# Cross-attention on eight cores: value products placed between key scores, first queries copied on chip

**Profile.** How to read it: one execution, slowest core, us unless ns; L and a number is a source line. 1 busy time by engine, 2 the same in 40 slices (tenths; PEclk the granted TensorE clock), 3 DMA queues, 4 the chain that set the end, 5 groups by cost and what they waited for, 6 DMA issues and landing times.

```text
span 520.4 us, 10528 instructions; the slowest of 8 cores (515.1 to 520.4 us)
## 1 busy us (share of the span) xinstructions
PE 479.3 (92%) x4468; PEld 424.2 (82%) x4468; DVE 368.7 (71%) x402; ACT 201.5 (39%) x390; POOL 68.7 (13%) x45
## 2 busy tenths in 40 slices
PE   0893799999989999999999999999999999999992
PEld 0792588898969889898979898998889798988771
DVE  2522268778766787878787677878787778779686
ACT  4431124335633333335643334345533343343332
POOL 4301000003330000003330000004410000020001
PEclk9998679999979999999999999999999999999997
DMA  7975244074711817074714734174807662525301
GB/s 210 234 201 106 96 82 98 2 172 114 176 41 39 224 46 170 3 170 114 175 46 99 201 71 107 37 158 107 203 3 155 183 134 46 120 59 121 80 1 35
DMA packets 22206, 57.79 MB, mean 111 GB/s; under 512 B 11080, under 2 KB 11208, under 8 KB 21904
## 3 DMA queue, kind: packets, MB, share of 16 engines
q1 hardware_dynamic: 22160, 57.12, 46.5%
HBM read 18.28 MB, written 0.46 MB: 36 GB/s over the span
## 4 chain that ended last, share of the span: by engine, by line
PE 78%; DVE 8%; DMA 7%; issue 3%; SPq 2%; ACT 1%; POOL 0%; ACTq 0%; DVEq 0%; POOLq 0%
PE ps_keys L403 14%; PE ps_rows L383 8%; PE ps_o L420 7%; PE ps_v L363 6%; PE ps_k L341 5%; PE ps_v L364 5%; PE ps_v L365 5%; PE ps_k L342 4%; PE ps_k L343 4%; DMA kk_sb<-k_hi_sb 4%; PE ps_v L341 3%; PE ps_k L363 3%; DMA raw_sb<-ctxT 3%; PE ps_k L364 3%; PE ps_k L365 3%
## 5 line engine op out<-in xcount | busy, mean ns | idle before, releaser
L820 DVE TENSOR_REDUCE m_raw_sb<-ps_rows 112x1 f32<-112x1500 f32 x64 | 110.1, 1721 | 95.3 <-PE ps_rows L383 95.3
L832 DVE TENSOR_REDUCE p_sum_sb<-p_ring_sb 125x112 f32<-125x1344 f32 x63 | 160.2, 2543 | 0.0
L678 ACT ACTIVATE p_ring_sb<-ps_keys 125x448 f32<-125x448 f32 x192 | 97.7, 544 | 68.0 <-PE ps_keys L403 68.0
L403 PEld LDWEIGHTS ps_keys<-qt_sb,kk_sb 99*125 99x125 f32 x768 | 100.3, 191 | 13.3 <-ACT p_ring_sb L678 6.9
L403 PE MATMUL ps_keys<-qt_sb,kk_sb 99*125 99x112 f32 x768 | 102.5, 270 | 3.5 <-ACT p_ring_sb L678 3.5
L363 PE MATMUL ps_v<-wv_hi_sb,c_hi_sb 128*125 128x256 f32 x248 | 73.4, 296 | 0.0
L364 PE MATMUL ps_v<-wv_lo_sb,c_hi_sb 128*125 128x256 f32 x248 | 69.9, 282 | 0.0
L365 PE MATMUL ps_v<-wv_hi_sb,c_lo_sb 128*125 128x256 f32 x248 | 69.9, 282 | 0.0
L341 PE MATMUL ps_k<-c_hi_sb,wk_hi_sb 128*128 128x500 f32 x124 | 53.0, 427 | 13.8 <-DVE c_lo_sb L805 12.3
L383 PE MATMUL ps_rows<-kk_sb,qt_sb 97*112 97x500 f32 x192 | 56.3, 403 | 7.5 <-issue 7.5
L984 POOL TENSOR_TENSOR qt_sb<-q_sb,const_sb 96x448 fp32r<-96x448 f32 x16 | 14.9, 932 | 323.2 <-PE ps_keys L403 293.9
(11 more groups left out here) (80 smaller groups left out, 625.9 us busy)
## 6 DMA issues: line engine op xcount, KB each, us to landing
kk_sb<-k_hi_sb SPq DMA_DIRECT2D x128, 187.5 KB, 3.3
raw_sb<-ctxT SPq DMA_DIRECT2D x24, 500.0 KB, 4.9
kk_sb<-k_lo_sb SPq DMA_DIRECT2D x64, 187.5 KB, 3.3
q_sb<-q_nat_sb SPq DMA_DIRECT2D x48, 28.0 KB, 1.9
p_ring_sb<-wvT SPq DMA_DIRECT2D x2, 512.0 KB, 11.6
p_ring_sb<-wqT SPq DMA_DIRECT2D x1, 1024.0 KB, 10.3
wo_out_sb<-woT SPq DMA_DIRECT2D x1, 1024.0 KB, 6.2
p_ring_sb<-wkT SPq DMA_DIRECT2D x1, 768.0 KB, 13.5
```

Source lines behind the costliest of these rows:

```text
L403: mm = nc.tensor.matmul(ps_keys[n % 2][0:SC, c * PW:(c + 1) * PW], kk[0:KR + 3, j, at:at + SC], q, start=True, stop=True)
L678: nc.scalar.activation(p_ring[0:SC, u % NPR, i * SH:(i + 1) * SH], ps_keys[n % 2][0:SC, 0:SH * PW].rearrange("p (c n) -> p c n", c=SH), AC ...
L820: nc.vector.tensor_reduce(m, ps_rows[0:PW, :, 0:SQ], AX.XY, ALU.max).then_inc(raw_max_ready, 1)
L832: nc.vector.tensor_reduce(p_sum[0:SC, t % 2, j], p_ring[0:SC, u % NPR].rearrange("p c n -> p n c"), AX.X, ALU.add).then_inc(sum_ready, 1)
```

**Old kernel.**

| what | value |
|---|---|
| time, median of 3 runs | 522.13 us (521.26 to 524.61) |
| profiled execution, its time | 522.18 us |
| its span (slowest core, core 2) | 520.4 us |
| spans of the 8 cores | 515.1 to 520.4 us |
| busy: PE / PEld / DVE / ACT / POOL | 479.3 / 424.2 / 368.7 / 201.5 / 68.7 us |
| PE busy in 100 to 500 us | 395.76 of 400 us |
| PE busy in 0 to 40, 40 to 80 and 480 to 520.4 us | 25.26, 27.95 and 30.70 us |
| granted TensorE clock in 36 to 44, 51 to 70 and 85.6 to 113 us | 1.00, 0.59 and 1.00 |
| one cast of a group of queries (ScalarE, 128x224) | 0.38 us |
| one chunk sum of a unit (VectorE, L832), mean | 2.543 us |

**Task.**

```python
Q = (x @ Wq.T + bq).reshape(B, 56, 32, 16)
K = (ctx @ Wk.T + bk).reshape(B, 1500, 32, 16)
V = (ctx @ Wv.T + bv).reshape(B, 1500, 32, 16)
scores = einsum('blhd,bvhd->bhlv', Q, K) / sqrt(16)
attn = softmax(where(mask, scores, -inf), -1)
o = einsum('bhlv,bvhd->blhd', attn, V).reshape(B, 56, 512)
z = x + o @ Wo.T + bo
out = layernorm(z) * ln_g + ln_b
```

**Change tried.** Four things are moved. In steps 2 to 14 the block of value products is taken apart: four of them (one for each column group) follow each of the twelve key scores of the step's second unit, and projections of K and V move into the place where the block stood. The first batch entry's queries are laid out by twelve copies, eight from high and four from low halves, six on ScalarE and six on VectorE, instead of twelve transfers; the last key weights are split ahead of the queries, and the second half of the value weights is subtracted on GpSimd. Evictions, row maxima and normalisations are reordered to suit. At the end two chunk sums go to GpSimd as trees of additions, the first output tile's sums come earlier on VectorE, and the last normalisation comes after the first tile's root.

```diff
@@ load_queries: now only for batch entries 1 to 3
-                if b:
-                    sp.wait_ge(qt_ready, b * NG)
+                sp.wait_ge(qt_ready, b * NG)
...
-            sp.wait_ge(q_lo_ready, NG)
-            load_queries(0)
@@ TensorE
+            def score_keys_and_times_v(u, i, before):
+                t, j = divmod(u, NJ)
+                n = u * NSH + i
+                g = before % NG
+                if i == 0:
+                    pe.wait_ge(max_row_ready, u + 1)
+                    pe.wait_ge(exp_done, (before + 1) * NJ * NSH)
+                    if before:
+                        pe.wait_ge(mul_ready, before)
+                    if g % 2 == 0:
+                        pe.wait_ge(v_ready, (before + 2) * NV)
+                pe.wait_ge(exp_done, n - 1)
+                q = qt[0:KR + 3, t % 2, j].rearrange("p h l -> p (h l)")
+                for c in range(SH):
+                    at = (i * SH + c) * SC
+                    mm = nc.tensor.matmul(ps_keys[n % 2][0:SC, c * PW:(c + 1) * PW], kk[0:KR + 3, j, at:at + SC], q,
+                                          start=True, stop=True)
+                    if c == SH - 1:
+                        mm.then_inc(keys_done, 1)
+                    for head in range(NJ):
+                        at = g * P + 32 * head
+                        nc.tensor.matmul(
+                            ps_o[32 * head:32 * head + 32, 0:PW], v_sb[0:SC, i * SH + c, at:at + 32],
+                            p_ring[0:SC, (before * NJ + head) % NPR, i * SH + c],
+                            start=(i + c == 0), stop=(i * SH + c == NCH - 1), skip_group_check=True)
...
@@ TensorE, steps 2 to 14 (first two units)
-                project_k(t, 1, range(0, 1))
+                project_k(t, 1, range(0, 2))
                 score_keys(u, 0)
                 score_keys(u, 1)
-                project_k(t, 1, range(1, 2))
+                project_k(t, 1, range(2, 3))
                 score_keys(u, 2)
-                project_k(t, 1, range(2, 3))
 
                 score_rows(u + 1)
                 project_k(t, 1, range(3, 4))
-                times_v(t - 2)
+                project_k(t, 2, range(0, 3))
+                turn_max(u + 1)
+                project_k(t, 2, range(3, 4))
+                project_v(t, 0, 2)
+                score_keys_and_times_v(u + 1, 0, t - 2)
+                score_keys_and_times_v(u + 1, 1, t - 2)
+                project_v(t, 2, 3)
+                score_keys_and_times_v(u + 1, 2, t - 2)
                 denominators(t - 2)
-                turn_max(u + 1)
-                project_k(t, 2, range(0, 1))
-                score_keys(u + 1, 0)
-                score_keys(u + 1, 1)
-                project_k(t, 2, range(1, 2))
-                score_keys(u + 1, 2)
-                project_k(t, 2, range(2, 3))
@@ ScalarE, start
             evict_k_hi(0, 2)
+            split_wk_hi(1)
             evict_v(0, 1)
             for g in range(NG):
                 act.wait_ge(q_raw_ready, g + 1)
                 nc.scalar.copy(q_nat[:, 0, g], q_raw[:, g].rearrange("p (b l) -> p b l", b=B)).then_inc(q_hi_ready, 1)
-            split_wk_hi(1)
+            act.wait_ge(q_hi_ready, NG)
+            for j in range(NJ):
+                nc.scalar.copy(q32[0:32, :, j], q_nat[32 * j:32 * j + 32, 0, :, 0].bitcast(F32)).then_inc(q32_set_act, 1)
+            for j in range(2):
+                nc.scalar.copy(q32[32:64, :, j], q_nat[32 * j:32 * j + 32, 0, :, 0].bitcast(F32)).then_inc(q32_set_act, 1)
+            evict_v(0, 2)
             split_wv_hi(1)
-            evict_v(0, 2)
...
-            act.wait_ge(wv_lo_ready, 2)
+            act.wait_ge(wv_lo_last_ready, 1)
             evict_k_hi(1, 0)
+            evict_max(0)
             evict_k_hi(1, 1)
-            evict_max(0)
@@ ScalarE, steps 2 to 14
                 evict_max(u + 1)
+                evict_k_hi(t, 2)
                 exps(u + 1)
-                evict_k_hi(t, 2)
...
+                evict_v(t, 0)
                 evict_max(u + 2)
-                evict_v(t, 0)
@@ VectorE, start
             evict_k_lo(0, 2)
+            split_wk_lo(1)
...
-            split_wk_lo(1)
-            split_wv_lo(1)
+            for j in range(2, NJ):
+                nc.vector.tensor_copy(q32[32:64, :, j], q_nat[32 * j:32 * j + 32, 0, :, 0].bitcast(F32)).then_inc(
+                    q32_set_dve, 1)
+            dve.wait_ge(q_lo_ready, NG)
+            for j in range(NJ):
+                nc.vector.tensor_copy(q32[64:96, :, j], q_nat[32 * j:32 * j + 32, 1, :, 0].bitcast(F32)).then_inc(
+                    q32_set_dve, 1)
+            row_max(0)
             evict_k_lo(1, 0)
             evict_k_lo(1, 1)
-            row_max(0)
@@ VectorE, steps 2 to 15
                 chunk_sum(u)
+                evict_k_lo(t, 2)
+                row_max(u + 2)
                 if t < LAST:
                     normalise(t - 2)
-                row_max(u + 2)
-                evict_k_lo(t, 2)
@@ VectorE, last step
+            row_max(u)
+            chunk_sum(u - 1)
+            row_max(u + 1)
             tile_sum(0)
+            row_max(u + 2)
+            normalise(LAST - 1)
+            row_max(u + 3)
             chunk_sum(u + 2)
             for i in range(NSH):
                 part_sum(u + 3, i)
-            normalise(LAST)
             root_inverse(0)
...
+            normalise(LAST)
             tile_sum(1)
@@ GpSimd
             query_blocks(0)
+            pool.wait_ge(wv_hi_ready, 2)
+            nc.gpsimd.tensor_tensor(wv_lo[:, 1], wv_raw[:, 1], wv_hi[:, 1].bitcast(F32),
+                                    ALU.subtract).then_inc(wv_lo_last_ready, 1)
...
+            tree = v_sb[0:SC, 0:6, 0:PW]
+            for j in range(2):
+                u = LAST * NJ + j
+                part = p_ring[0:SC, u % NPR]
+                pool.wait_ge(exp_done, (u + 1) * NSH)
...
+                nc.gpsimd.tensor_tensor(tree, part[:, 0:6], part[:, 6:12], ALU.add).then_inc(tree_step, 1)
...
+                nc.gpsimd.tensor_tensor(p_sum[0:SC, LAST % 2, j], tree[:, 0], tree[:, 2],
+                                        ALU.add).then_inc(tail_sum_ready, 1)
```

More of the change, by code:

```diff
@@ L142, in build_program @@
         q32_loaded = sem("q32_loaded")
+        q32_set_act = sem("q32_set_act")
+        q32_set_dve = sem("q32_set_dve")
         wo_loaded = sem("wo_loaded")
@@ L154, in build_program @@
         wv_lo_ready = sem("wv_lo_ready")
+        wv_lo_last_ready = sem("wv_lo_last_ready")
         c_hi_ready = sem("c_hi_ready")
@@ L177, in build_program @@
         sum_ready = sem("sum_ready")
+        tree_step = sem("tree_step")
+        tail_sum_ready = sem("tail_sum_ready")
         pv_done = sem("pv_done")
@@ L305, in _ @@
                     sp.dma_start(bo_out[:, :], bo.partition_broadcast(P)).then_inc(wo_loaded, 16)
-                    sp.wait_ge(q32_loaded, B * 12 * 16)
+                    sp.wait_ge(q32_loaded, (B - 1) * 12 * 16)
                     sp.dma_start(y[0:TR], x_rows.rearrange("(i p) n -> p i n", p=TR)).then_inc(x_in, 16)
@@ L354, in project_v @@
                     if step % 8 == 0:
-                        if t in (0, 2) and n == 0:
-                            pe.wait_ge(wv_lo_ready, t // 2 + 1)
+                        if t == 0 and n == 0:
+                            pe.wait_ge(wv_lo_ready, 1)
+                        if t == 2 and n == 0:
+                            pe.wait_ge(wv_lo_last_ready, 1)
                         if bank_taken(t, "v", n):
@@ L438, in denominators @@
                     for i in range(NSH):
-                        pe.wait_ge(sum_ready, t * NJ + 4 + i)
+                        pe.wait_ge(sum_ready, t * NJ + 2 + i)
                         mm = nc.tensor.matmul(
@@ L443, in denominators @@
                             start=(i == 0), stop=(i == NSH - 1), skip_group_check=True)
-                pe.wait_ge(sum_ready, t * NJ + 3 if t == LAST else (t + 1) * NJ)
+                if t == LAST:
+                    pe.wait_ge(sum_ready, t * NJ + 1)
+                    pe.wait_ge(tail_sum_ready, 2)
+                else:
+                    pe.wait_ge(sum_ready, (t + 1) * NJ)
                 for j in range(NJ - 1 if t == LAST else NJ):
@@ L478, in _ @@
             turn_max(0)
-            project_k(1, 2, range(0, 1))
+            project_k(1, 2, range(0, 2))
             score_keys(0, 0)
             score_keys(0, 1)
-            project_k(1, 2, range(1, 2))
+            project_k(1, 2, range(2, 3))
             score_keys(0, 2)
             score_rows(1)
-            project_k(1, 2, range(2, 4))
-            project_v(1, 0, 4)
+            project_k(1, 2, range(3, 4))
+            project_v(1, 0, 5)
             turn_max(1)
-            project_v(1, 4, 6)
+            project_v(1, 5, 7)
             score_keys(1, 0)
             score_keys(1, 1)
-            project_v(1, 6, 7)
+            project_v(1, 7, 8)
             score_keys(1, 2)
             score_rows(2)
-            project_v(1, 7, 13)
```

(72 more changed lines are left out.)

**Predicted.** TensorE was taken to set the time nearly everywhere, with only the first step and the tail waiting for others. From 522 us: 18 off for the first step, 3 off for the tail, 8 added for alternation, 509; settled on 508, range 496 to 519.

**Effect.** Change in run time: +4.3%.

The kernel became slower: 545.28 us (544.42 to 545.83) against 522.77 us, a ratio of 1.0427 with a 95% interval of 1.0389 to 1.0466. The profiled execution after has a span of 543.7 us on its slowest core (core 1), 23.3 us more than before.

A forecast was written before the change was run, and what follows sets the result against it.

The forecast's parts named there:

- the tail: End of the kernel: two chunk sums and the first output tile's sums leave VectorE's closing chain, partly hidden, 3 us off.
- what one chunk loses by alternating: Thirteen steps, 156 chunks: alternating key and value products drains the column-group overlap, 0.05 us a chunk, 8 us lost.
- its worst case: Strongest way to slower: each chunk pays the full 0.19 us of entering and draining, 30 us, giving 531 us; slower 0.07.
- The discount for hidden weight loads: Alternating chunks: part of 0.12 us extra comes back, since a key's weight load can hide behind it; 0.05 us taken.
- The first step: Step 1: copies replace twelve query transfers, first score rows at 42 us, 9 us earlier, clock stays up; 18 us off.

**Why the prediction was wrong.**

The prediction was 508 us, and the kernel took 545.28 us, against 522.77 us before. One term of the sum was mis-sized by some 30 us and alone turned the sign; a smaller one, the tail, came to nothing.

**The failed term: what one chunk loses by alternating.** In the second unit of steps 2 to 14, four value products now follow each key product; the five are called a chunk here. The mechanism was named: four products in column groups of 32 overlap inside a block, and alternating them with key products of the whole array drains that overlap at every chunk. It was sized at 0.05 us a chunk, 8 us for 156 chunks, on the ground that part would come back because the key's weight load could hide behind the value products. It did not hide. The key's load came 0.17 us behind the small loads and started only with its own product, 0.33 us after the four value products had begun, where the block needs 0.19 us for such a set. The first value product then came 0.24 us after the key, where keys in a row stand 0.10 us apart. Most of that second gap is the same load: where a key followed a projection its load had run ahead, and the values came after 0.14 to 0.15 us. So some 0.24 us of the loss goes with leaving the column groups and 0.04 us with entering them. A chunk took 0.574 us and not 0.193 + 0.103 = 0.296 us. The loss is 0.28 us, more than five times what was taken and above even the 0.19 us that the prediction gave to its worst case.

**The main cause of the outcome** is this alternation. With the value products put back into one block, and all else as changed, the kernel took 507.2 us instead of 545.28 us, and the stretch from the fifth score rows to the last step's third unit 411.6 us instead of 449.2 us. With four key products in a row and then their sixteen value products it took 513.43 us: the cost follows the number of changes. It is the division of the array that costs, and hardly the number format. One float32 product over all 128 columns in place of the four (it leaves out three of the four heads) took 0.34 us a chunk, with the number format still changing. Keys read as plain float32, so that only the division changes, still came 0.33 us behind the value products, and a chunk took 0.73 us. The Trainium skill, TensorEngine Tiling (Array Packing), Key Properties, says that a change of the tiling mode drains TensorE. This case's traces agree, and they give the price: 0.28 us for going into four column groups and out again, by the distance of 0.574 us from key to key against 0.296 us.

Where the sign went wrong is also seen in the evidence used. A lone set of column products was on record before, in the denominators, which held the engine 0.31 us until the next product; the value products in the changed kernel hold it 0.33 us. That row was right. The discount for hidden weight loads had no row behind it, and neither had the omission of the entrance. In the trace before, the block began at 211.62 us, 0.32 us after the last projection, where two projections stand 0.23 us apart:

```profile
211.07 0.39 PE L342 MATMUL ps_v<-c_lo_sb,wk_hi_sb 128*128 128x500 f32 x1
211.30 0.39 PE L343 MATMUL ps_v<-c_hi_sb,wk_lo_sb 128*128 128x500 f32 x1
```

The 0.12 us by which the lone set was over a set in the block, and these 0.09 us, make an estimate of 0.21 us a chunk, or 33 us for 156. That is enough to turn the sign without any of the runs that came later.

**The first step was right.** Copies on ScalarE and VectorE in place of twelve transfers were put at 18 us and gave 17.4 us. The first score rows came at 44.52 us instead of 51.40 (forecast 42). Step 0 itself ran later on this core: its last key eviction began at 30.09 us on ScalarE, and at 27.72 us before. On the other seven cores the first score rows came at 40.5 to 42.6 us, as forecast. From the first to the fifth score rows took 23.7 us instead of 34.2 (forecast 22 to 24), at a granted clock of 1.00 and not 0.59 (51 to 70 us).

**The tail gave nothing where 3 us were taken.** Two chunk sums and the first tile's sums did leave VectorE's chain, but another chain stood close behind it. Before, the work that ended last ahead of the last reciprocal was VectorE's sums; after, it was TensorE's products (the last exponentials, keys and value products). So from the third unit of the last step to that reciprocal it took 533.04 - 517.40 = 15.64 us instead of 16.57, only 0.9 us less. Then 0.85 us was lost: reciprocal to end took 10.66 us instead of 9.81. The last normalisation now runs beside GpSimd's two products over 112x512 (533.63 to 536.23 us), and two of its small operations took 0.69 and 1.33 us instead of 0.31 and 0.28. In the kernel before, it was a later VectorE operation (L961) that fell beside those products, and it took 1.45 us against 0.75 after. In the changed kernel the two stretched operations end at 534.94 and 536.30 us, each just behind one of GpSimd's products (534.89 and 536.23). That GpSimd's work holds them is read from this coincidence in both traces; no run tested it.

**A smaller cost beside it.** With the block back, the stretch from the fifth score rows to the last step's third unit still took 411.6 us against 408.4 before. TensorE's products stood idle for 411.58 - 404.88 = 6.7 us of it, and before for 408.38 - 404.14 = 4.2 us, which is 2.5 of the 3.2 us. They waited 5.2 us for maxima in 11 cases, against 0.9 us in 1 case before, and 1.4 us for exponentials against 3.3 us. Nine of the 11 waits stand at the same three places in every fourth step. Which of the moves brings them was not tested, and the cause stays open.

**What to carry to other kernels.**

Where products in column groups and products of the whole array can be kept apart, long blocks were cheaper here: count the changes between divided and whole array, and price each pair at what a lone set shows in the trace, entrance and exit both, before adding any credit. A busy engine at full clock says nothing of its pace; the distance from start to start does. Where a wait of TensorE is followed by a stretch at a lower granted clock, removing the wait can give both back: here 6.9 us of start, and 10.5 us of clock and stalls in the step behind it.

**What the runs showed of the hardware that was not expected.**

- The weight load of a whole-array product did not run ahead of column-group products: it came after 0.17 us of idle time and began with its own product, so that each change delayed the value products behind the key as well (0.24 us, against 0.14 to 0.15 us where the load had run ahead). Behind a float32 product of the whole array the same load began 0.17 us after that product did, and had no idle time.
- Changing the number format at every chunk cost little, 0.04 us at most: 0.34 us against the 0.30 us that were estimated for a key product and a float32 product of this size.
- In the kernel before, a wait of 1.37 us at 149.2 us was followed by a granted clock of 0.50 from 150 to 155 us, the lower of the clock's two levels (1.2 GHz); after, the page shows 0.9 or more in every slice but the last.
